# Retiling the interaction layers: tiles of 4 fields x 32 maps, the maps twice in PSUM, and part of the low halves on GpSimd

### What is the reference?

```python
e = jnp.stack([tbl_0[ids[:, 0]], ..., tbl_38[ids[:, 38]]], axis=1)     # (1024, 39, 16)
...
h = x                                                                  # x = e
for i, S in enumerate([128, 128, 128]):
    Fk = h.shape[1]                                                    # 39, then 64, 64
    Wr = Ws[i].reshape(F0, Fk, S)
    out = jax.nn.relu(jnp.einsum('bfd,bgd,fgs->bsd', x, h, Wr) + bs[i][None, :, None])
    if i != n_layers - 1:
        h, direct = (out[:, :S // 2], out[:, S // 2:])
    else:
        direct = out
    outs.append(direct)
z = jnp.sum(jnp.concatenate(outs, axis=1), axis=-1)                    # (1024, 256)
...
h = jnp.concatenate([z, dense_ctx], axis=1)
h = jnp.maximum(h @ W_top1 + b_top1, 0.0)
h = jnp.maximum(h @ W_top2 + b_top2, 0.0)
y = h @ W_top3
```

### What was edited?

- Layers 1 and 2: a tile is now 4 fields x 32 maps. A partition's field row is one of 4 x 10, loaded by four DMAs per chunk (`xa`); the 64 maps come in two halves of 32, each repeated four times over the partitions. ScalarE writes them by relus from the accumulator straight into a PSUM bank, once "straight" (half 0, two relus of 64 rows) and once "turned" (half 1, four relus of 32 rows). VectorE reads them there, broadcast over the tiles of an operation. `h_rows` and its DMAs are gone.
- A layer of 20 tiles is 8 product operations of 2 or 3 tiles instead of 5 of 4 tiles. Layer 0 is 4 operations instead of 2.
- 26 of the 47 tiles are split. In layers 1 and 2, 6 tiles of each have their low half made by GpSimd (two operations of 3 tiles); the other 14 low tiles of a chunk are made by VectorE, from a product that lies in PSUM (`zd`).
- The order is layer 1 of chunk c, layer 0 of c+1, layer 2 of c, so that two chunks are in flight. The accumulator ring has 2 banks instead of 4.
- The MLP runs once every 8 chunks, on 256 columns, in seven pieces between the matmuls of a layer 1 (the last time at the end), all through one PSUM bank that the transposes use too.
- GpSimd's gathers are cut up between its low halves; all ids are loaded and turned to indices at the start. SyncE issues the stores of `x_rows`.
- The loops over chunks are unrolled in the program.

The diff, cut to its core:

```diff
-QI, QN = 5, 8
-RJ, RN = 4, 16
-SPLIT_OPS = ((1,), (0, 1), (0, 1))
-PLAIN_OPS = ((0,), (2, 3, 4), (2, 3, 4))
-ORDER = ((0, 1), (2, 0, 3, 1, 4), (2, 0, 3, 1, 4))
-PLAIN_RING, SPLIT_RING, ACC_RING = 4, 2, 4
...
+Q, HALVES = 4, 2
+TILES = FP // Q
...
+BATCH_CHUNKS = 8
+NB = BATCH_CHUNKS * B
+BATCHES = CHUNKS // BATCH_CHUNKS
...
+P1, D1, F3, F1 = Op("pool", 0, 0, 3), Op("dve", 0, 3, 2), Op("plain", 0, 5, 3), Op("plain", 0, 8, 2)
+D2, P3, D3, F2 = Op("dve", 1, 0, 2), Op("pool", 1, 2, 3), Op("dve", 1, 5, 2), Op("plain", 1, 7, 3)
+D0 = Op("dve", 0, 0, 2)
+FA, FB, FC = Op("plain", 0, 2, 2), Op("plain", 0, 4, 2), Op("plain", 0, 6, 1)
+L0_UV = {D0: (1, 1), FA: (0, 0), FB: (0, 2), FC: (1, 3)}
+PRODUCTS = ((D0, FA, FB, FC), (P1, D1, F3, F1, D2, P3, D3, F2), (P1, D1, F3, F1, D2, P3, D3, F2))
+MATMULS = ((FA, FB, FC, D0), (D1, F3, P1, F1, D2, F2, D3, P3), (D1, F3, P1, F1, D2, F2, D3, P3))
...
+PLAIN_RING, POOL_RING, SPLIT_RING, ACC_RING, HB_RING = 3, 2, 4, 2, 3
...
+def hb_no(layer, c, half):
+    return 2 * HALVES * c + HALVES * (layer - 1) + half
...
-        xa = sb("xa", [P, 2, QI, N])
-        hb = [sb(f"hb{n}", [P, RJ, N]) for n in (1, 2)]
-        hst = sb("hst", [P, N])
+        xa = sb("xa", [P, 2, TILES, N])
+        zp = sb("zp", [P, PLAIN_RING, 3, N])
+        zs = sb("zs", [P, POOL_RING, 3, N])
+        zh = sb("zh", [P, SPLIT_RING, 3, N], F32R)
+        zl = sb("zl", [P, SPLIT_RING, 3, N], F32R)
+        r01 = sb("r01", [P, 2, N])
+        r2 = sb("r2", [P, N])
...
+        hb = [ps(f"hb{n}", [P, N]) for n in range(HB_RING)]
+        zd = ps("zd", [P, 2, N])
+        misc = ps("misc", [P, N])
...
+            def low(layer, c, op):
+                n, slot = POOL_NO[layer, c, op], SPLIT_NO[layer, c, op] % SPLIT_RING
+                pool.wait_ge(high_ready, SPLIT_NO[layer, c, op] + 1)
+                nc.gpsimd.tensor_tensor(zl[:, slot, 0:op.tiles], zs[:, n % POOL_RING, 0:op.tiles],
+                                        zh[:, slot, 0:op.tiles].bitcast(F32), ALU.subtract).then_inc(pool_low, 1)
...
+            for c in range(CHUNKS):
+                low(1, c, P1)
+                gather(c + 3, range(0, 1))
+                gather(c + 3, range(1, 2))
+                low(1, c, P3)
+                gather(c + 3, range(2, 6))
+                low(2, c, P1)
+                gather(c + 3, range(6, 8))
+                gather(c + 3, range(8, 10))
+                low(2, c, P3)
...
+                maps = hb[hb_no(layer, c, op.half) % HB_RING]
+                return xa[:, c % 2, op.tile0:op.tile0 + op.tiles, :], maps[:].unsqueeze(1).to_broadcast([P, op.tiles, N])
...
+            def product(layer, c, op):
+                rows = rows_of(layer)
+                if layer > 0:
+                    dve.wait_ge(xa_loaded[c % 2], Q * 16 * (c // 2 + 1))
+                    dve.wait_ge(hb_ready, hb_no(layer, c, op.half) + 1)
+                a, b = operands(layer, c, op)
+                if op.kind == "plain":
+                    n = PLAIN_NO[layer, c, op]
+                    if n >= PLAIN_RING:
+                        dve.wait_ge(used, USED_NO[PLAIN_OP[n - PLAIN_RING]] + 1)
+                    nc.vector.tensor_tensor(zp[0:rows, n % PLAIN_RING, 0:op.tiles], a, b, ALU.mult).then_inc(plain_ready, 1)
+                elif op.kind == "pool":
+                    n = POOL_NO[layer, c, op]
+                    if n >= POOL_RING:
+                        dve.wait_ge(pool_low, n - POOL_RING + 1)
+                    nc.vector.tensor_tensor(zs[0:rows, n % POOL_RING, 0:op.tiles], a, b, ALU.mult).then_inc(split_product, 1)
+                else:
+                    n = DVE_NO[layer, c, op]
+                    if n >= 1:
+                        dve.wait_ge(dve_low, n)
+                    nc.vector.tensor_tensor(zd[0:rows, 0:op.tiles], a, b, ALU.mult).then_inc(split_product, 1)
+            def low(layer, c, op):
+                rows, slot = rows_of(layer), SPLIT_NO[layer, c, op] % SPLIT_RING
+                dve.wait_ge(high_ready, SPLIT_NO[layer, c, op] + 1)
+                nc.vector.tensor_tensor(zl[0:rows, slot, 0:op.tiles], zd[0:rows, 0:op.tiles],
+                                        zh[0:rows, slot, 0:op.tiles].bitcast(F32), ALU.subtract).then_inc(dve_low, 1)
+            def layer0(c):
+                dve.wait_ge(l0_loaded, 16 * 2 * ROT * (c + 1))
+                product(0, c, D0)
+                product(0, c, FA)
+                product(0, c, FB)
+                product(0, c, FC)
+                low(0, c, D0)
+            def layer12(layer, c):
+                product(layer, c, P1)
+                product(layer, c, D1)
+                product(layer, c, F3)
+                low(layer, c, D1)
+                product(layer, c, F1)
+                product(layer, c, D2)
+                product(layer, c, P3)
+                low(layer, c, D2)
+                product(layer, c, D3)
+                product(layer, c, F2)
+                low(layer, c, D3)
+            def sums(c):
+                m, k = c // BATCH_CHUNKS % 2, c % BATCH_CHUNKS
+                dve.wait_ge(acc_copied, LAYER_NO[1, c] + 1)
+                nc.vector.tensor_reduce(sum01[:, m, k], r01[:, c % 2].rearrange("p (d b) -> p b d", b=B), AX.X,
+                                        ALU.add).then_inc(r01_summed, 1)
+                dve.wait_ge(acc_copied, LAYER_NO[2, c] + 1)
+                nc.vector.tensor_reduce(sum2[:, m, k], r2[:].rearrange("p (d b) -> p b d", b=B), AX.X,
+                                        ALU.add).then_inc(r2_summed, 1)
...
+            for c in range(CHUNKS):
+                layer12(1, c)
+                if c + 1 < CHUNKS:
+                    layer0(c + 1)
+                if c >= 1:
+                    if c // BATCH_CHUNKS >= 2 and c % BATCH_CHUNKS == 1:
+                        dve.wait_ge(mlp_done, PIECES * (c // BATCH_CHUNKS - 2) + T1)
+                    sums(c - 1)
+                layer12(2, c)
+            sums(CHUNKS - 1)
...
+            for c in range(CHUNKS):
+                m = MLP_STEP.get(c)
+                matmuls(1, c, D1)
+                if c + 2 < CHUNKS:
+                    if c - 1 in MLP_STEP:
+                        pe.wait_ge(mlp_copied, PIECES * (MLP_STEP[c - 1] + 1))
+                    transpose(c + 2)
+                for i, op in enumerate((F3, P1, F1, D2, F2, D3)):
+                    matmuls(1, c, op)
+                    if m is not None:
+                        mlp(m, i)
+                matmuls(1, c, P3)
+                if c + 1 < CHUNKS:
+                    matmuls(0, c + 1, FA)
+                    if m is not None:
+                        mlp(m, PIECES - 1)
+                    matmuls(0, c + 1, FB)
+                    matmuls(0, c + 1, FC)
+                    matmuls(0, c + 1, D0)
+                for op in MATMULS[2]:
+                    matmuls(2, c, op)
+            for piece in range(PIECES):
+                mlp(BATCHES - 1, piece)
...
+            def maps_straight(layer, c, src, first):
+                maps_free(layer, c, 0)
+                bank = hb[hb_no(layer, c, 0) % HB_RING]
+                relu(bank[low_rows, :], src, slice(first, first + H), layer - 1)
+                relu(bank[high_rows, :], src, slice(first, first + H), layer - 1).then_inc(hb_ready, 1)
+            def maps_turned(layer, c, src, first, quarters):
+                if 0 in quarters:
+                    maps_free(layer, c, 1)
+                bank = hb[hb_no(layer, c, 1) % HB_RING]
+                for q in quarters:
+                    start = first + P // Q * ((q + 1) % 2)
+                    last = relu(bank[P // Q * q:P // Q * (q + 1), :], src, slice(start, start + P // Q), layer - 1)
+                if Q - 1 in quarters:
+                    last.then_inc(hb_ready, 1)
...
+            for c in range(CHUNKS):
+                m = MLP_STEP.get(c)
+                high(1, c, P1)
+                high(1, c, D1)
+                if c >= 1:
+                    out2(c - 1)
+                if c + 2 < CHUNKS:
+                    copy_xt(c + 2)
+                if m is not None:
+                    mlp(m, 0)
+                high(1, c, D2)
+                if m is not None:
+                    mlp(m, 1)
+                high(1, c, P3)
+                if m is not None:
+                    mlp(m, 2)
+                high(1, c, D3)
+                if m is not None:
+                    mlp(m, 3)
+                    mlp(m, 4)
+                if c + 1 < CHUNKS:
+                    high(0, c + 1, D0)
+                if m is not None:
+                    mlp(m, 5)
+                src = accumulated(1, c)
+                maps_straight(2, c, src, H)
+                maps_turned(2, c, src, H, range(Q))
+                high(2, c, P1)
+                relu(r01[low_rows, c % 2, :], src, low_rows, 1).then_inc(acc_copied, 1)
+                if m is not None:
+                    mlp(m, 6)
+                high(2, c, D1)
+                if c + 1 < CHUNKS:
```

(203 more changed lines are left out.)

584 lines of the change are left out of this document (144 added, 440 removed).

### Where does the old version spend its time?

How to read it: one execution, slowest core, us unless ns; L and a number is a source line. 1 busy time by engine, 2 the same in 40 slices (tenths; PEclk the granted TensorE clock), 3 DMA queues, 4 the chain that set the end, 5 groups by cost and what they waited for, 6 DMA issues and landing times.

```text
span 1397.1 us, 12753 instructions
## 1 busy us (share of the span) xinstructions
PE 1279.7 (92%) x4032; PEld 730.8 (52%) x4032; DVE 1231.7 (88%) x582; ACT 425.8 (30%) x412; POOL 547.8 (39%) x341
## 2 busy tenths in 40 slices
PE   0589999999999999999999999999999999899997
PEld 0245555555555555565555555556545555456555
DVE  0588899898999989899998989989898998989994
ACT  0232333233223323333332322333322332333221
POOL 7628810487007840088303880058600783000000
PEclk9899999999999999999999999999999999999998
DMA  5758765557765555676655676555677655567410
GB/s 124 168 145 178 155 126 106 126 116 146 149 144 115 110 136 116 144 155 117 124 118 123 135 155 142 104 124 115 138 144 150 117 107 136 111 144 152 105 34 1
DMA packets 110342, 176.56 MB, mean 126 GB/s; under 512 B 48126, under 2 KB 53478, under 8 KB 102135
## 3 DMA queue, kind: packets, MB, share of 16 engines
q1 hardware_dynamic: 59269, 160.92, 53.8%
q10 hardware_dynamic: 40594, 12.67, 4.4%
q0 software_dynamic: 10464, 2.79, 2.4%
HBM read 163.66 MB, written 12.65 MB: 126 GB/s over the span
## 4 chain that ended last, share of the span: by engine, by line
DVE 55%; issue 18%; DMA 16%; PE 7%; POOL 1%; DVEq 1%; ACT 1%; SPq 0%; ACTq 0%; POOLq 0%
DVE zl L424 21%; DVE zp L409 19%; DVE zs L418 15%; DMA xa<-x_rows 14%; PE acc L538 5%; POOL xg L354 1%; DMA xg<-in_table,index 1%; DMA hb<-x_rows 1%; PE h_ps L559 1%; DVE sum L430 1%; DMA hb<-h_rows 0%; ACT zh L627 0%; PE h_ps L551 0%; PE h_ps L549 0%; SPq L276 0%
## 5 line engine op out<-in xcount | busy, mean ns | idle before, releaser
L538 PE MATMUL acc<-zp,wp 128*128 128x512 f32 (+1 forms) x1792 | 806.1, 597 | 22.2 <-DVE zp L409 22.2
L354 POOL DMA_INDIRECT xg<-in_table,index x320 | 533.8, 1668 | 599.5 <-issue 517.6
L538 PEld LDWEIGHTS acc<-zp,wp 128*128 128x128 f32 (+1 forms) x1792 | 337.4, 191 | 391.1 <-issue 352.7
L627 ACT CAST zh<-zs 128x2048 fp32r<-128x2048 f32 (+1 forms) x160 | 290.6, 1817 | 761.4 <-DVE zs L418 721.8
L538 PE MATMUL acc<-zh,ws 128*128 128x512 f32 (+1 forms) x1216 | 449.7, 430 | 48.0 <-DVE zl L424 47.7
L409 DVE TENSOR_TENSOR zp<-xa,hb 128x2048 f32<-128x2048 f32 x189 | 431.5, 2283 | 0.0
L418 DVE TENSOR_TENSOR zs<-xa,hb 128x2048 f32<-128x2048 f32 x126 | 288.1, 2286 | 92.0 <-DMA xa<-x_rows 87.8
L424 DVE TENSOR_TENSOR zl<-zs,zh 128x2048 fp32r<-128x2048 f32 (+1 forms) x160 | 348.5, 2178 | 3.2 <-ACT zh L627 3.1
L538 PEld LDWEIGHTS acc<-zh,ws 128*128 128x128 f32 (+1 forms) x1216 | 229.0, 188 | 162.1 <-DVE zl L424 95.6
L538 PE MATMUL acc<-zl,ws 128*128 128x512 f32 (+1 forms) x608 | 238.5, 392 | 0.0
L538 PEld LDWEIGHTS acc<-zl,ws 128*128 128x128 f32 (+1 forms) x608 | 114.7, 189 | 41.8 <-issue 23.2
(11 more groups left out here) (29 smaller groups left out, 121.2 us busy)
## 6 DMA issues: line engine op xcount, KB each, us to landing
hb<-h_rows SPq DMA_DIRECT2D x63, 1024.0 KB
xa<-x_rows SPq DMA_DIRECT2D x160, 256.0 KB, 9.6
ly<-x_rows SPq DMA_DIRECT2D x93, 320.0 KB
lx<-x_rows SPq DMA_DIRECT2D x93, 160.0 KB
h_rows<-hst ACTq DMA_DIRECT2D x64, 128.0 KB, 2.3
xg<-in_table,index POOLq DMA_INDIRECT x320, 6.8
x_rows<-xt ACTq DMA_DIRECT2D x64, 40.0 KB, 1.6
wp<-in_w SPq DMA_DIRECT2D x2, 768.0 KB, 12.0
```

The lines of the kernel that those rows point to most:

```text
L354: nc.gpsimd.indirect_dma_start(xg[:, k, m, :], None, io["table"], bass.IndirectOffsetOnAxis(index[:, k, m:m + 1].bitcast(U32), 0)).then_in ...
L538: last = nc.tensor.matmul(out, w, z, start=(first and n == 0), stop=(final and n == len(passes) - 1))
L627: nc.scalar.copy(zh[0:rows, slot, 0:tiles], zs[0:rows, slot, 0:tiles]).then_inc(high_ready, 1)
```

### What were the times without the change?

| what | value |
|---|---|
| time, median of 3 runs | 1396.9 us |
| the profiled execution's span | 1397.1 us |
| TensorE (PE) busy | 1279.7 us, 92% |
| weight loads (PEld) busy | 730.8 us, 52% |
| VectorE (DVE) busy | 1231.7 us, 88% |
| ScalarE (ACT) busy | 425.8 us, 30% |
| GpSimd (POOL) busy | 547.8 us, 39% |
| chain of waits: DVE, issue, DMA, PE | 55%, 18%, 16%, 7% |
| DVE reduces over positions (33) | 62.5 us |
| PE: first and second MLP layer, in its rows h_ps<-sum and h_ps<-h | 15.8 and 17.2 us in the rows of lines 549 and 559 |
| DMA | 176.56 MB, 126 GB/s |

### What was predicted before the run?

TensorE (96% busy) and VectorE (92%) were both taken to nearly bound the kernel. 72 us start + 1296 for 32 chunks of 40.5 - 6 + 18 gave about 1380, raised to 1385 us for imperfect overlap, range 1345 to 1425.

### Faster or slower?

The kernel now needs 2.6% more time.

The changed kernel took 1434.22 us in the median of 4 runs (1432.82 to 1436.66), the kernel before 1396.3 us beside it: a ratio of 1.0256, 95% interval 1.0216 to 1.0295. It is slower by 38 us where the forecast was 12 us faster.

A forecast was written before the change was run, and what follows sets the result against it.

The forecast's parts named there:

- the tiles: TensorE's tile work per chunk: 37.0 us to become 35.7 us through more split tiles, 42 us less over 32 chunks.
- the latency term: Before layer 2, 8.9 us of ScalarE queue, low half and handover against 5.7 us of layer 0's matmuls: 3.2 us gap per chunk.
- VectorE is no longer the bound: VectorE's work per chunk was to go from 37.7 to 36.7 us, and 7.6 us of DMA waits to vanish.
- the full clock was taken for granted: All TensorE matmuls were priced at the old kernel's spacing; the gap counted only as 3.2 us lost per chunk.
- the last chunk and the end: The missing last layer 0 was to save 6 us; a serial MLP at the end was to add 18 us.
- the start: TensorE's first layer-1 matmul was to come at about 72 us.
- the MLP batches within the loop: The MLP in the chunk loop was to add about 0.9 us per chunk.
- The rival that was named: GpSimd's low halves and PSUM operands delay VectorE or split tiles: 1.2 us more per chunk, 1425 us; slower overall had 0.31.

### Why was the prediction wrong?

**The main cause of the measured outcome** is that TensorE idles once per chunk before layer 2 and that its granted clock then falls to half speed. The idle time, 2.83 us in most of 31 chunks, was foreseen; the fall, about 1.6 us in each of 27 chunks, was not. With five unread matmuls put into the idle time of the chunks without an MLP batch, and nothing else changed but a wait for the copy that uses the same PSUM bank, the kernel took 1396.6 us instead of 1434.2 (1399.5 us for the kernel before, beside it). So the fall carries the 38 us by which the changed kernel is slower: 41.7 of the 55 us by which its span of 1434.9 us exceeds the 1380 us that the forecast was added up to. Without it the change is worth next to nothing (a ratio of 0.9973, 95% interval 0.9952 to 0.9995): what it saves is eaten by the idle time. Moving one relu of ScalarE behind a cast shortened the idle time by 0.57 us, and with both edits the kernel took 1373.7 us, 2.0% less than the kernel before.

**Right: the tiles.** At 0.86 us for a plain tile and 0.68 us for a split one, 37.0 us of tile work per chunk were to become 35.7 (7 tiles x 0.18 us: 40 us over 32 chunks; the 42 us that were forecast come from rounding). A chunk of the changed kernel whose clock stays up takes 39.50 us, of which 2.83 us are idle: 36.7 us are left for tiles and transposes, against a forecast of 36.4 (35.7 and 0.7).

**Right: the latency term.** The prediction walked through ScalarE's queue (two relus that write the first half of the maps, four that write the turned half, a cast, the direct relu, a cast), then VectorE's low half, and set 8.9 us of it against 5.7 us of layer 0's matmuls: a gap of 3.2 us. It measured 2.83 us, and the chain of waits runs through exactly these instructions. In the last chunk, which has no layer 0 to fill it, the latency stands alone, with 8.50 us. A chunk was forecast at 39.6 us without the MLP; with the clock up it took 39.50.

**Right: VectorE is no longer the bound.** Its products of 3 tiles take 1.75 us from PSUM as they took from SBUF, the waits for replicated DMAs are gone, and its busy time fell from 1231.7 to 1188.2 us.

**Wrong, and the step that failed: the full clock was taken for granted.** The sum took every matmul, also those right behind the new gap, at the spacing that the kernel before shows, and put a fall of the clock at nothing; from 600 to 1000 us that kernel has a granted clock of 1.00. But from 100 us on, that kernel's idle times before a matmul of its layers were at most 2.5 us (0.50 us before the matmul at 114 us, 2.29 before the one at 257 us), and the forecast itself had one of about 3 us in every chunk. The trace of the kernel before also holds the sign, outside those 400 us: at 586 us a gap of 1.97 us and at 133 us one of 2.46 us are followed by half speed (a mean of 0.72 over the 6 us from either point), while those of 3.24 us at 91 us, 2.29 us at 257 us and 2.50 us at 1084 us are not. The gap was in the sum as time lost; that it also slows what follows was not. Measured: 41.13 us per chunk with the fall, 39.50 without. The filled gaps took 41.7 us off the stretch from the second to the last layer 2 (128.5 to 1390.2 us in the changed kernel, 129.2 to 1349.2 us with the filling). The Trainium skill has this on its page "TensorE: Matmul & The Clock Gate", section "HAM oscillation — how this bites in real kernels": a loop that lets TensorE idle in each turn pays the return to full clock in each turn. This trace agrees: half speed behind all 27 gaps of 2.83 us. In its section "Part 1: The HAM clock gate (the "warmup" mystery)" the same page of the Trainium skill says of the rise to full clock that its point varies, because what watches TensorE does not start anew with the kernel. No run here shows that of the fall: with the relu moved, gaps of the same 2.26 us were followed by a fall (581 us) and by none (622 us), and what decides between them stays open.

**Wrong in the last chunk and the end.** 6 us were taken off because the last chunk has no next layer 0. That layer 0 is what fills the wait, so without it TensorE idled 8.50 us and nothing was saved. The serial MLP at the end was put at 18 us; it took from 1409.5 to 1434.9 us, 25.4 us. Its short matmuls, with a ScalarE step between them, ran at a mean granted clock of 0.59 (1409 to 1434 us): three f32 matmuls of 256 columns took 3.2 us there (1.22 + 1.15 + 0.87) against 1.7 in the middle of the kernel. With layer 2 ahead of it at a lower clock (17.3 us for 15.0) and its last relu and sum (1.9 us), the end was 11.6 us longer than forecast.

**Off, and against the others: the start.** Layer 2 of the first chunk started at 89.0 us; the terms of the forecast put it at 96.6 (72 for the first matmul of layer 1, then 15.0 of layer 1, 0.7 of transposes, 5.7 of layer 0 and the gap of 3.2). (The first layer 1 even started at 59 us, but then layer 0 of the second chunk waited until 80 us, as VectorE waited 7.8 us for its operands, whose transfers had been issued right behind 2.6 MB of replicated fields.)

The terms add up, from the forecast of 1380 us before it was rounded up: -7.6 (start), +41.7 (clock), +6 (last chunk), +3.3 (the MLP batches within the loop, three times 50.2 - 39.5 us with the filling, 32.1 us, for 28.8), +11.6 (end) is 1435.0 us, beside a span of 1434.9. Two small terms more cancel: the two falls that the filling left (+3.2), and 31 chunks that each took 0.1 us less than forecast (-3.1).

**The rival that was named** (GpSimd's low halves or operands in PSUM make VectorE late, 1425 us) came near the time for a wrong reason. GpSimd takes 3.49 us for 3 tiles, but no matmul waits for it.

**Left open:** what decides whether a gap of about 2 to 3 us is followed by a fall; and how much of the gap would stay if ScalarE's relus were out of the way. With the one relu moved, VectorE was through the three products that it makes before its first low half 0.58 us before ScalarE's cast, so that, by an estimate from this trace, a faster ScalarE alone would take 0.6 of the 2.26 us. That was not tried: the turned relus read the accumulator bank that layer 2 wants next, so that they cannot simply go behind its start.

### What carries over to other kernels?

When a change leaves TensorE idle in every turn of a loop, price the gap twice: the time itself, and the matmuls behind it at half clock, here 2.8 us and another 1.6. A per-engine sum at the old kernel's spacing holds only where the granted clock of the old kernel can be kept; look at that column in 2 us windows right behind the longest gap, since its mean over the kernel (0.95 here) looks harmless. And with fewer chunks in flight, the order of the engine that empties PSUM sets the gap: put first what releases the next matmul, and fill what is left with other matmuls. Unread ones are a test of the cause more than a cure: they gave back the clock, not the gap.

### What did the runs show of the hardware that was not expected?

- Added work made the kernel faster: ten more matmul records in most chunks (5 f32 matmuls, 2.32 us) took it from 1434.2 to 1396.6 us, with the granted clock up from 0.97 to 1.00 over the same 400 us.
- The length of a gap does not decide alone. All 27 gaps of 2.83 us were followed by a fall, and none of those of 0.53 to 1.35 us before layer 2. Of the gaps of 2.26 us 21 of 27 were; of those of 2.19 us none of three in the changed kernel (807 us) and two of three with the filling (784 us); in the kernel before, one of 1.97 us was (586 us), and those of 2.50 us (1084 us) and 3.24 us (91 us) were not.
- VectorE's product of a field tile from SBUF and a map from PSUM, 3 tiles, took 1748 ns, as with two SBUF operands (1752 ns), while GpSimd read and wrote SBUF beside it.
- ScalarE's relu of 512 columns took 0.65 us into 32 partitions and 0.68 us into 64: four turned relus cost four times one.
